# A first stage on 392 columns, a memory stage in three phases, and another bank for two output products

## The diff under test

The first stage multiplies four tiles (392 valid columns) at once instead of one, takes its first weights and patches in three chunks, and keeps all its hidden values in a larger buffer. The memory stage works on three steps at once instead of two: queries of step `a`, scores and best slots of step `b`, and the product with the found values of step `c`; that product has a bank of its own, and the variance of the normed values is computed from the norm's statistics. The last product of the stage is handed to the start of the next one. In the line and rotary attention the output product goes to bank 1, where queries and keys were, instead of bank 2, where the scores go; the waits on `room` and on `kT` move accordingly. The diff shows the rotary attention; the line attention has the same edits, without the wait at `nxt == 0`. Several semaphores are shared between stages.

```diff
-        w1t = load("tokens", "tok_w1", chunked("tok_w1"))
+        w1t = early_words.take([P, PC, D])
...
@@ -515,17 +514,17 @@
             nc.scalar.copy(oT[:, lane, 0:DC], bank(lane, 3)[:, 0:D].rearrange("p (c t) -> p c t", c=DC)
                            ).then_inc(s["oT"], 1)
 
-        def project_out(pe, s, w, i, lane):
+        def project_out(pe, s, w, i, lane, k=2):
             pe.wait_ge(s["oT"], s.done(i, lane))
             for c in range(DC):
-                mm = pe.matmul(bank(lane, 2)[:, 0:D], oT[:, lane, c], w[:, c],
+                mm = pe.matmul(bank(lane, k)[:, 0:D], oT[:, lane, c], w[:, c],
                                start=(c == 0), stop=(c == DC - 1))
             mm.then_inc(s["y_psum"], 1)
 
-        def residual(dve, s, room, chain, bias, i, lane):
+        def residual(dve, s, room, chain, bias, i, lane, k=2):
             dve.wait_ge(s["y_psum"], s.done(i, lane))
             n = tile_of(i, lane)
-            src = bank(lane, 2)[:, 0:D]
+            src = bank(lane, k)[:, 0:D]
             if bias is not None:
                 chain.link(nc.vector.tensor_tensor(y[:, lane], src, bias[:], ALU.add))
                 src = y[:, lane]
...
-            patches = cut.take([P, TILES, PC, P])
-            first_in, patches_in = sem("first_in"), sem("patches_in")
-            u_psum, hid_ready, y_psum = sem("tok_u"), sem("tok_hid"), sem("tok_y")
-            y_room = sem("tok_y_room")
+            patches = cut.take([P, PC, TILES, P])
+            cut.at = arena_words - DC * TILES * P
+            hid = cut.take([P, DC, TILES, P])
+            GROUP, HALVES = 2, 2
+            PART = TILES // HALVES
+            chunk_in = [sem(f"tok_chunk{g}") for g in range(PC // GROUP)]
+            patches_in, hid_clear = sem("patches_in"), sem("tok_hid_clear")
+            u_psum, hid_ready, y_psum, y_out = sem("tok_u"), sem("tok_hid"), sem("tok_y"), sem("tok_y_out")
+
+            def u_bank(half, m):
+                return ps[:, 4 * half + m, 0:HALF]
+
+            def y_bank(t):
+                return ps[:, 4 * (t // PART) + t % 2, 0:D]
...
+                for g, signal in enumerate(chunk_in):
+                    ks = slice(g * GROUP, (g + 1) * GROUP)
+                    sp.dma_start(w1t[:, ks], chunked("tok_w1")[:, ks]).then_inc(signal, 16)
+                    sp.dma_start(patches[:, ks, 0:PART], a["patches"][:, ks, 0:PART]).then_inc(signal, 16)
                 load_group(sp, "tokens")
-                sp.dma_start(patches[:, 0:LANES], a["patches"][:, 0:LANES]).then_inc(first_in, 16)
+                sp.dma_start(patches[:, :, PART:], a["patches"][:, :, PART:]).then_inc(patches_in, 16)
                 load_group(sp, "tokens_out")
-                sp.dma_start(patches[:, LANES:TILES], a["patches"][:, LANES:TILES]).then_inc(patches_in, 16)
-                for g in ("gate", "big"):
+                for g in ("big", "gate"):
                     load_group(sp, g)
...
+                def u(half, m, k):
+                    return pe.matmul(u_bank(half, m).rearrange("p (t b s) -> p t b s", t=PART, b=PAIR),
+                                     w1t[:, k, m * P:(m + 1) * P],
+                                     images(patches[:, k, half * PART:(half + 1) * PART]),
+                                     start=(k == 0), stop=(k == PC - 1))
+
+                for k in range(PC):
+                    if k % GROUP == 0:
+                        pe.wait_ge(chunk_in[k // GROUP], 32)
+                    for m in range(DC):
+                        mm = u(0, m, k)
+                        if k == PC - 1:
+                            mm.then_inc(u_psum, 1)
                 pe.wait_ge(patches_in, 16)
-                with pe.Fori(0, STEPS - 1) as i:
-                    step(i + 1)
+                for m in range(DC):
+                    for k in range(PC):
+                        mm = u(1, m, k)
+                    mm.then_inc(u_psum, 1)
+                need(pe, "tokens_out")
+                for t in range(TILES):
+                    if t % PART == 0:
+                        pe.wait_ge(hid_ready, DC * (t // PART + 1))
+                    if t % PART >= 2:
+                        pe.wait_ge(y_out, t - 1)
+                    for k in range(DC):
+                        mm = pe.matmul(y_bank(t), hid[:, k, t], w2t[:, k], start=(k == 0), stop=(k == DC - 1))
+                    mm.then_inc(y_psum, 1)
 
             def scalar(act, before):
                 need(act, "tokens")
+                act.wait_ge(hid_clear, 1)
+                for half in range(HALVES):
+                    for m in range(DC):
+                        act.wait_ge(u_psum, half * DC + m + 1)
+                        nc.scalar.activation(
+                            hid[:, m, half * PART:(half + 1) * PART].rearrange("p t (b s) -> p (t b) s", b=PAIR)[:, :, 0:TOK],
+                            u_bank(half, m).rearrange("p (q s) -> p q s", s=TOK), ACT.Silu, bias=b1t[:, m:m + 1]
+                            ).then_inc(hid_ready, 1)
...
+            def pipeline(steps, before):
+
+                through(zip_longest(before, steps(0, None, None)))
+                through(steps(1, 0, None))
+                for i in range(STEPS - 2):
+                    through(steps(i + 2, i + 1, i))
+                through(steps(None, STEPS - 1, STEPS - 2))
+
+            LAST = STEPS - 1
...
-                def steps(nxt, cur):
-                    for l in lanes(cur):
-                        pe.wait_ge(e["rq"], after(cur))
-                        pe.wait_ge(room["room"], room.done(cur, l))
+                def turn_weights(c, l):
+                    pe.wait_ge(e["w"], done(c, l))
+                    for k in range(SC):
+                        mm = pe.transpose(bank(l, 2 + k // 4)[:, (k % 4) * P:(k % 4 + 1) * P],
+                                          scores[:, l, k * P:(k + 1) * P], ident[:])
+                    mm.then_inc(e["wT_psum"], 1)
+
+                def find(c, l):
+                    pe.wait_ge(e["wT_lo"], done(c, l))
+                    pe.wait_ge(e["wT_hi"], done(c, l))
+                    pe.wait_ge(room["room"], room.done(c, l))
+                    for k in range(SC):
+                        mm = pe.matmul(bank(l, 1)[:, 0:D], wT[:, l, k], mvv[:, k], start=(k == 0), stop=(k == SC - 1))
+                    mm.then_inc(e["found_psum"], 1)
+
+                def steps(a, b, c):
+                    if a == 0:
+                        for k in range(2):
+                            mm = pe.matmul(bank(0, k)[0:RDP], mrw[:], mkt[:, k * 512:(k + 1) * 512], start=True, stop=True)
+                        mm.then_inc(e["rk_psum"], 1)
+                        pe.wait_ge(e["rk"], 1)
+                    for l in lanes(c):
+                        turn_weights(c, l)
+                    for l in lanes(b):
+                        pe.wait_ge(e["rq"], after(b))
+                        if c is None:
+                            pe.wait_ge(room["room"], room.done(0, l))
+                        else:
+                            pe.wait_ge(e["wT_lo"], done(c, l))
+                            pe.wait_ge(e["wT_hi"], done(c, l))
                         for k in range(2):
                             mm = pe.matmul(bank(l, 2 + k), rqT[0:RDP + 1, l], rkT[:, k * 512:(k + 1) * 512],
                                            start=True, stop=True)
                         mm.then_inc(e["scores"], 1)
+                    for l in lanes(c):
+                        find(c, l)
+                    for _ in range(5):
+                        yield
+                    for l in lanes(a):
+                        norm_turn(pe, s, a, l)
+                    yield
+                    yield
+                    if a is not None:
+                        pe.wait_ge(s["xT"], s.done(a, LANES - 1))
+                        for k in range(DC):
+                            mm = pe.matmul(all_images(bank(0, 0)[:, 0:LANES * VALID]), mqp[:, k], both_lanes(xT[:, :, k]),
+                                           start=(k == 0), stop=(k == DC - 1))
                         mm.then_inc(e["q_psum"], 1)
-                    yield
...
+                pipeline(steps, before)
                 pe.wait_ge(e["logvar"], 1)
-                pe.wait_ge(e["found"], 1)
-                pe.matmul(bank(0, 1)[:, 0:TILES], counted[:], flat(logvar), start=True, stop=True).then_inc(e["mean"], 1)
+                pe.matmul(bank(0, 0)[:, 0:TILES], counted[:], flat(logvar), start=True, stop=True).then_inc(e["mean"], 1)
+                for l in range(LANES):
+                    turn_weights(LAST, l)
+
+                def rest_of():
+                    for l in range(LANES):
+                        find(LAST, l)
+                    yield
+
+                return rest_of()
...
+                def take(c, l):
+                    dve.wait_ge(e["found_psum"], done(c, l))
+                    t = total[:, c % 2, l:l + 1]
+                    second.link(nc.vector.reciprocal(t, t))
```

(152 more changed lines are left out.)

160 lines of the change are left out of this document (71 added, 89 removed).

## The program it belongs to

```python
def _L0_tok_ref(x, W1, b1, W2, b2):
    patches = _patchify(x, P)                     # 16 x 49 x 768
    h = jax.nn.silu(jnp.einsum('blk,kd->bld', patches, W1) + b1)
    return jnp.einsum('bld,de->ble', h, W2) + b2
...
    # L1_attn: scores of lines from pairs of projections, causal softmax, output product
    scores = jnp.einsum('bqhc,bkhc->bhqk', L_q, JL_k) * _SCALE
    attn = jax.nn.softmax(jnp.where(causal, scores, -jnp.inf), axis=-1)
    out = jnp.einsum('bhqk,bkhd->bqhd', attn, v).reshape(B, T, D)
    return out @ W_out.T + b_out
...
    # L2_ffn: memory of 1024 slots, the best 8 for each token, and a gate
    query = jnp.einsum('bsh,dh->bsd', hidden_states, q_proj_w)
    rq = jnp.einsum('bsd,rd->bsr', query, router_w)
    rk = jnp.einsum('nd,rd->nr', aux_keys, router_w)
    scores = jnp.einsum('bsr,nr->bsn', rq, rk) / math.sqrt(RD) + reliability_mask
    top_scores, top_idx = jax.lax.top_k(scores, K)
    log_var = jnp.log1p(variance)
    normalized_var = log_var / (log_var.mean() + 1e-06)
    h1 = jax.nn.gelu(hidden_states @ unc_w1.T + unc_b1, approximate=False)
    learned = h1 @ unc_w2.T + unc_b2
    gate = sigmoid(gate_w1 * clip(normalized_var * 0.5 + sigmoid(learned) * 2.5, 0, 5) + gate_bias)
    agg = jnp.einsum('bsk,bskh->bsh', softmax(top_scores), aux_values[top_idx])
    out = hidden_states + gate[..., None] * agg
...
    # L3_attn: 16 heads of 16, rotary Q and K, causal softmax, output product
```

## Baseline

| | |
|---|---|
| time, median of 3 runs | 778.92 us (776.5 to 779.23) |
| profiled execution, its time | 777.49 us |
| its span in the profile | 775.7 us |
| TensorE products busy | 622.8 us (80%) |
| VectorE busy | 430.2 us (55%) |
| ScalarE busy | 231.3 us (30%) |
| GpSimd busy | 165.7 us (21%) |
| chain that ended last | TensorE 58%, VectorE 27%, ScalarE 5%, issue 5%, GpSimd 4%, DMA 1% |

### One profiled run, no edit

The page is one execution under the profiler, slowest core; times in us unless marked ns, Lnnn a source line. Parts: engine busy times, 40 slices in busy tenths (PEclk is TensorE's granted clock), DMA queues, the critical chain, the costliest instruction groups (busy, mean ns, idle before and its releaser), DMA issues.

```text
span 775.7 us, 11622 instructions
## 1 busy us (share of the span) xinstructions
PE 622.8 (80%) x4479; PEld 466.7 (60%) x4479; DVE 430.2 (55%) x999; ACT 231.3 (30%) x507; POOL 165.7 (21%) x243
## 2 busy tenths in 40 slices
PE   6989778899999965777779789887777755897586
PEld 5977655456666652544578678775555543554375
DVE  0167653112112246888865787556755546878866
ACT  1343332122222102542542244233221232433332
POOL 2020124300000047553511322022110003312310
PEclk9999967999999987886989999899788876989889
DMA  9970032401111159010000000000000000000001
GB/s 289 403 323 1 2 133 90 131 27 41 49 48 41 41 161 295 9 28 0 1 1 1 1 3 3 2 2 1 1 0 1 0 0 1 1 1 1 0 9 35
DMA packets 28422, 42.17 MB, mean 54 GB/s; under 512 B 6849, under 2 KB 24145, under 8 KB 27090
## 3 DMA queue, kind: packets, MB, share of 16 engines
q1 hardware_dynamic: 26834, 37.26, 13.9%
q0 software_dynamic: 1536, 4.20, 1.7%
HBM read 33.30 MB, written 8.14 MB: 53 GB/s over the span
## 4 chain that ended last, share of the span: by engine, by line
PE 58%; DVE 27%; ACT 5%; issue 5%; POOL 4%; DMA 1%; SPq 0%; DVEq 0%; ACTq 0%; POOLq 0%
PE ps L1014 9%; PE ps L1035 5%; PE ps L1832 4%; PE ps L578 3%; PE ps L974 3%; PE ps L1631 2%; DVE arena L1671 2%; PE ps L2023 2%; PE ps L739 2%; PE ps L488 2%; PE ps L2009 2%; PE ps L980 2%; PE ps L473 2%; DVE stat L377 2%; PE ps L1819 2%
## 5 line engine op out<-in xcount | busy, mean ns | idle before, releaser
L387 POOL TENSOR_TENSOR rstd<-meanvar,eps 128x1 f32<-128x1 f32 x64 | 12.1, 190 | 299.9 <-DVE meanvar L382 299.9
L1014 PE MATMUL ps<-experts,xT 128*128 x160 | 72.2, 594 | 2.4 <-ACT xT L1076 2.4
L1165 DVE TENSOR_TENSOR on<-on,ps 128x512 f32<-128x512 f32 x20 | 13.8, 689 | 75.2 <-ACT on L1082 75.2
L433 ACT COPY xT<-ps 128x256 f32<-128x256 f32 x48 | 16.1, 374 | 119.5 <-PE ps L428 119.5
L428 PE MATMUL ps<-w_ident,xn 128*128 128x128 f32 x112 | 21.4, 311 | 36.0 <-DVE xn L396 35.8
L1014 PEld LDWEIGHTS ps<-experts,xT 128*128 128x128 f32 x160 | 30.2, 190 | 32.6 <-issue 31.7
L1200 POOL DMA_INDIRECT experts<-y_slots,slot_out x16 | 15.5, 969 | 132.5 <-DMA y_slots<-y 128.2
L428 PEld LDWEIGHTS ps<-w_ident,xn 128*128 128x128 f32 x112 | 13.6, 154 | 48.5 <-issue 40.7
L1035 PE MATMUL ps<-experts,oT 128*128 x160 | 38.1, 381 | 1.0 <-DVE y L1172 1.0
L1082 ACT ACTIVATE on<-ps 128x512 f32<-128x512 f32 x20 | 11.9, 597 | 88.0 <-PE ps L1014 88.0
L390 POOL TENSOR_TENSOR rstd<-rstd,half_power 128x1 f32<-128x1 f32 x64 | 36.0, 563 | 5.0
(11 more groups left out here) (278 smaller groups left out, 1439.4 us busy)
## 6 DMA issues: line engine op xcount, KB each, us to landing
experts<-in_moe_up SPq DMA_DIRECT2D x8, 1024.0 KB, 13.6
experts<-in_moe_down SPq DMA_DIRECT2D x8, 512.0 KB, 15.1
x_slots<-padded SPq DMA_DIRECT2D x1, 2560.0 KB, 12.7
arena<-x_slots SPq DMA_DIRECT2D x20, 128.0 KB, 2.2
y_slots<-y SPq DMA_DIRECT2D x20, 128.0 KB, 1.7
arena<-in_patches SPq DMA_DIRECT2D x1, 2304.0 KB, 11.5
experts<-in_q_w SPq DMA_DIRECT2D x2, 1024.0 KB, 6.2
common<-in_moe_up SPq DMA_DIRECT2D x1, 1024.0 KB, 13.1
```

The costliest lines, as they stand in the source:

```text
L1014: mm = pe.matmul(ps[half_of(g), 4 + 2 * (i % 2) + side, 0:FF], xgT[:, i % 2, c, half_of(g)], by_expert[:, owners[i * SIDES + g], at:at + F ...
```

## Timing with the edit

Faster: a run takes 5.3% less time than it did.

The changed kernel takes 737.14 us (median of 4 runs, 735.4 to 737.81) and the kernel before, on the same chip, 779.08 us: a ratio of 0.9466, with a 95% interval of 0.944 to 0.9492. The profiled execution has a span of 735.0 us, against 775.7.

The account below looks back on a forecast made before the run. TensorE is busy for 80% of the span, but the prediction took the wait that ends last as what counts. 778.9 - 7 (first stage) - 20 (memory) - 5 (rotary) - 5 (line attention) = about 741 us, range 729 to 757.

Parts of the forecast that it names:

- The terms of the prediction's sum: Whole kernel: 778.9 less 7 (first stage), 20 (memory stage), 5 (rotary attention) and 5 (line attention), about 741 us.
- The product beside the maxima: Memory stage: the 7.1 us product with the found values would run beside VectorE's maxima of the next step.
- The end of the memory stage: Last product beside gate and next norm; first maximum to gate about 66 us instead of 91; 20 counted for the stage.
- The length of a round: Memory stage: TensorE's own work in order limits a full round to an estimated 19 us, against 21.9 before.
- The feared case: Memory rounds stay at 21.9 us; the additional round costs 22, over the 17 gained elsewhere: about 784 us; slower: 0.04.
- The first stage: Start of kernel: TensorE chain of 31.4 us falls to 23.7, gain 7.7; waiting for chunks takes some back, 7 counted.
- The bank of the output products: Rotary and line attention: scores start some 3 us earlier, 1.8 us a rotary step comes through; 5 counted for each attention.

## Afterwards

### Why the prediction was right, and where its steps were off

The forecast was about 741 us with a range of 729 to 757; 737.1 us were measured. The kernel became faster mainly because of the memory stage: with that stage put back alone it took 761.9 us instead of 737.1, so this stage brings 24.8 of some 42 us. There TensorE now issues the scores that VectorE waits for ahead of its 7.1 us product and not behind it, and the stage's last product runs beside the gate and the next stage's start. The terms of the prediction's sum give 741.9 us, a gain of 37; 41.9 were measured.

**The product beside the maxima (right, and shown).** The prediction said that the 7.1 us product with the found values stood between the transposes and the next scores, and would run beside VectorE's maxima. With the product moved back ahead of the scores, and all else of the change in place, the kernel took 756.8 us, and a round took 23 to 24 us instead of 17 to 19; before the change it took 22 to 23. Three phases by themselves thus shorten no round; what does is that TensorE issues the scores first, so that VectorE has work during the product. The clock is a part of it that the prediction did not count: with the product moved back TensorE idles for 5.1 us in the second round, and its projections and transposes then take 7.24 us at a granted clock of 0.54, where the changed kernel does them in 4.15 at 1.00. That is 3.1 of the 6.6 us which this round loses.

**The end of the memory stage (mis-sized).** The prediction put the last product beside the gate and the next norm, but let the table loads and the gate's chain take part of the gain back: it cut the expected 25 us (from 91 to 66, first maximum to gate) down to 20. In sum nothing was taken back. The stretch measured 67.6 us (91.7 before), and up to the start of the rotary stage the gain is 25.0: about 15 in the rounds and 10 at the end. When VectorE took the last product before opening the gate, the end grew from 17.3 to 25.0 us and the kernel took 745.3; so 7.6 of the 10 come from opening the gate first, and the rest was not taken apart. This term, 20 where 25 were measured, is the main error of the sum.

**The length of a round (nearly right).** An estimated 19 us were to be TensorE's limit; 17.0 and 19.1 were measured for the two full rounds. The longer one has TensorE at a granted clock of 0.82 instead of 1.00: its product took 9.04 us on the chain, and that of the round before 6.93. The first weights were to be transposed 8 us after the first maximum; it was 12.0, since TensorE ran the next step's projections ahead of them, at a clock of 0.50. The feared case of rounds that stay at 21.9 us with one more behind them did not come: the rounds took 16.8, 17.0 and 19.1 us, and what lies behind the fourth maximum became shorter too, 17.3 us instead of 27.3.

**The first stage (right in the sum, by luck in its price).** A gain of 7.7 was worked out and 7 counted; at the router's first maximum it is 7.9. No run put this stage back alone. The price of 0.69 us for a product of 392 columns was taken from a rotary row, where the granted clock was 0.50 and outputs fill half of the partitions; at 1.00 four such rotary products took 1.54 us in the changed kernel, 0.39 each. In the first stage, at a granted clock of 1.00 and with outputs on all partitions, it was 18.18 / 24 = 0.76 us. That two differences nearly cancelled is luck. The wait for chunks, which was to take some back, does not show: TensorE is busy through all of the 18.2 us. Its weight loads stand 0.65 us apart until 9.35 us and 0.33 apart from there on; the cause stays open. The stage gained 6.3 us in length, and that it starts 2.4 us earlier, at 5.27 instead of 7.63, made up for the rest.

**The bank of the output products (mechanism right, sizes off).** The prediction let the scores start when the key blocks are done and gave 1.8 us for each rotary step, 5 over the steps, and 5 for the line attention. With the old bank put back the kernel took 750.8 us, so the bank is worth 13.7 in the changed kernel; against the kernel before, the two stretches that hold these attentions gained 9.1, which is 3.7 and 5.4. The softmax does start 1.9 us earlier. But two rotary steps, from key blocks to key blocks, went from 23.1 and 21.9 us to 19.3 and 18.4 (the first stayed at 19), 3.9 and 3.5 us less, more than the softmax's start explains. By the trace the rest is that the scores also became shorter: in the second step both lanes together took 5.50 us after a wait of 4 us and now take 1.54 us each. The windows of the two kernels show the granted clock during these scores, first before the change and then after it (stretch, its length, busy time of PE, PEld, DVE, ACT and POOL with records, the granted clock, where 1.00 is 2.4 GHz and 0.50 is 1.2 GHz, DMA share and GB/s).

```profile
679.89:685.32 5.43, 5.43 (x17) 1.89 (x17) 3.53 (x9) 0.00 (x0) 1.44 (x4) 0.50 0.00 0
```

```profile
642.50:646.17 3.67, 3.00 (x16) 1.11 (x16) 3.67 (x7) 0.06 (x1) 2.06 (x1) 1.00 0.02 4
```

Before, TensorE had been busy for 1.52 of the 5.50 us ahead of the scores; after, for 2.00 of 2.49. The query and key projection behind them starts 4.9 us earlier in the step. The Trainium skill says in "TensorE: Matmul & The Clock Gate", under "HAM oscillation — how this bites in real kernels", that waits for DMA between groups of products let the clock fall, so that each following group starts slow; the trace agrees with its 0.50 and 1.00, with a wait for VectorE in place of one for DMA. In "Perfetto Trace Analysis", under "Matmuls", it says that independent groups of products should rotate through the PSUM banks so that reading one out overlaps with the next group; the trace agrees, since the residual reads bank 1 at 644.96 us while the second lane's scores, begun at 644.71, go to the other banks.

The 13.7 and the 9.1 differ because the kernel with the old bank put back is not the kernel before in these stretches: it took 148.5 us for line attention and quantised layer, where the kernel before took 145.7, and 136.6 from the rotary stage's start to the end against 134.9. It keeps a new wait of the quantised layer's first product for the last residual of the line attention (1.5 us of idle time, ended by it), which the changed kernel has too. And its last scores of the line attention took 5.49 us at a granted clock of 0.50, where the kernel before took 2.85 at 1.00. What each of these is worth was not tried. The line attention's share is also the less certain one: the same code of that stretch took between 141.0 and 144.5 us in the four traces with the new bank.

### What to carry to other kernels

In a stage where two engines alternate, look for the long piece of work whose result nobody needs soon, and issue it right behind the piece that the other engine waits for: here 7 us of product behind 3.7 us of scores instead of ahead of them was worth 17.7 us in three rounds, the higher clock that came with it included. A stage that ends in a reduction over everything is a second place for this: work that the reduction does not need goes behind it and beside the next stage's start. And when a wait of an engine is shortened, count what the engine does next at the clock it will then have, not at the one the old trace shows.

### What the runs showed of the hardware

TensorE ran the start of the changed memory stage at the lower of its two clocks. In the 4.80 us ahead of the first scores it was busy for 2.44 us, and idle for the last 2.36; the scores, eight records, took 6.97 us, and those of the next step took 3.68. The windows from there on (columns as in those above) show the granted clock, 0.53 and then 0.50 up to the transposes and 1.00 in the product of the next round.

```profile
531.60:535.30 3.70, 3.70 (x5) 1.63 (x6) 0.61 (x4) 0.00 (x0) 0.00 (x0) 0.53 0.00 0
535.30:538.40 3.10, 3.10 (x5) 0.94 (x4) 2.58 (x5) 0.45 (x1) 0.00 (x0) 0.50 0.00 0
538.40:543.20 4.80, 1.02 (x5) 0.62 (x3) 4.22 (x7) 2.87 (x8) 0.00 (x0) 0.50 0.00 0
543.20:547.30 4.10, 4.05 (x15) 3.38 (x15) 2.34 (x9) 0.00 (x0) 2.27 (x6) 0.50 0.00 0
553.60:560.70 7.10, 7.10 (x35) 6.17 (x34) 6.69 (x12) 2.79 (x6) 0.00 (x0) 1.00 0.01 2
```

In the kernel before, the first scores took 3.71 us. What a full clock at this place would give was not tried.
